# Experts in units of 256 tokens, the first layer's weights stationary and loaded for each unit

## The edit

A unit is two tiles of one expert, 256 tokens; a pass has 39 units (PASS_UNITS), 78 in all. In the first layer the weights are stationary and 256 tokens move, so that the sums come out with hidden features on partitions and are not turned. The bias b1 then lies on partitions too; it is loaded as 32 rows and turned once. The sum with its bias goes to SBUF, and ScalarE and VectorE make the high and low halves from there. `mix` keeps only the second layer's weights on chip; the first layer's are loaded for each unit, 512 KB for each half, into a ring of four.

```diff
-PASS_TILES = (B * T + E * (P - 1)) // P
-TILE_COUNT = TOP * PASS_TILES
+PAIR = 2
+UNIT = PAIR * P
+PASS_UNITS = (B * T + E * (UNIT - 1)) // UNIT
+UNIT_COUNT = TOP * PASS_UNITS
-LISTS = 14
-ROWBUFS = 12
+LISTS = 8
+ROWBUFS = 6
+LAGGING = 2
+FIRSTS = 4
...
+            def load_first(u, e):
+                if u >= FIRSTS:
+                    sp.wait_ge(h_summed, 2 * (u - FIRSTS + 1))
+                for to, part in ((first_hi, split_dram[0]), (first_lo, split_dram[1])):
+                    sp.dma_start(to[:, u % FIRSTS, :, :].bitcast(F32), part[:, bass.ds(e * CC, CC), :]
+                                 ).then_inc(first_in[u % FIRSTS], 16)
...
+            for u in range(FIRSTS):
+                load_first(u, u)
             sp.wait_ge(listed_rows, 16 * NT * TOP)
-            for s in range(LISTS):
-                load(s)
-            for s in range(LISTS, TILE_COUNT):
-                load(s)
+            for u in range(LISTS):
+                load(u)
+            for u in range(UNIT_COUNT):
+                if u + FIRSTS < UNIT_COUNT:
+                    if u == E - FIRSTS:
+                        sp.wait_ge(table_made, 1)
+                    load_first(u + FIRSTS, u + FIRSTS if u + FIRSTS < E else
+                               sp.value_load(clipped_i[0:1, u + FIRSTS:u + FIRSTS + 1], min_val=0, max_val=E - 1))
+                if u + LISTS < UNIT_COUNT:
+                    load(u + LISTS)
...
+            def high_hidden(u, half):
+                act.wait_ge(h_made, 2 * u + half + 1)
+                if u >= 2:
+                    act.wait_ge(y_summed, u - 1)
+                pair = slice(2 * half, 2 * half + 2)
+                nc.scalar.activation(h_hi[:, u % 2, pair, :].rearrange("p f n -> p (f n)"),
+                                     h[:, pair, :].rearrange("p f n -> p (f n)"), ACT.Relu).then_inc(h_hi_made, 1)
...
+            for u in range(UNIT_COUNT):
+                if u % 2 == 0:
+                    es = experts_at(dve, expert_of, u)
+                if u:
+                    finish(u - 1, before)
+                before = es[u % 2]
+                if u + 1 < UNIT_COUNT:
+                    add_bias(u + 1, es[u % 2 + 1], 0)
+                    add_bias(u + 1, es[u % 2 + 1], 1)
+                    low_hidden(u + 1, 0)
+                if u + 2 < UNIT_COUNT:
+                    low_rows(u + 2)
+                if u + 1 < UNIT_COUNT:
+                    low_hidden(u + 1, 1)
...
+            def first_layer(u):
+                pe.wait_ge(first_in[u % FIRSTS], 32 * (u // FIRSTS + 1))
+                pe.wait_ge(x_lo_made, u + 1)
                 for f in range(FO):
+                    if u >= 2 and f % 2 == 0:
+                        pe.wait_ge(h_made, 2 * (u - 2) + f // 2 + 1)
+                    for a in range(CC):
+                        last = three_products(nc, ps_h[u % 2][f // 2][:, f % 2 * UNIT:(f % 2 + 1) * UNIT],
+                                              (first_hi[:, u % FIRSTS, a, f * P:(f + 1) * P], first_lo[:, u % FIRSTS, a, f * P:(f + 1) * P]),
+                                              (x_hi[:, u % 2, a, :], x_lo[:, u % 2, a, :]),
+                                              f % 2 == 0 and a == 0, a == CC - 1)
+                    if f % 2:
+                        last.then_inc(h_summed, 1)
...
+                if u + 1 < UNIT_COUNT:
+                    first_layer(u + 1)
+                if u + 2 < UNIT_COUNT:
+                    turn_rows(u + 2)
+                second_layer(u, es[u % 2])
```

More of the change, by code:

```diff
@@ L1165, in _ @@
             sp.wait_ge(rows_turned, units(NB - 1, False) + 2)
[L1166 to L1169, removed]
+            sp.dma_start(b2_sb[:, :, :].rearrange("p e n -> p (e n)"),
+                         b2.rearrange("(a e) n -> a (e n)", a=1).broadcast_to([P, E * C])).then_inc(biases_in, 16)
             for u in range(2):
@@ L1526, in _, with units_by_expert @@
                     turn_logits(n - 1)
-def tiles_by_expert(nc, dve, step, numbers, counts, row_of, expert_of, space):
-    own, whole_i, tiles, ends, passed, expert, skipped, beyond, clipped, word = space
+def units_by_expert(nc, dve, step, numbers, counts, row_of, expert_of, space):
+    own, whole_i, units, ends, passed, expert, skipped, beyond, clipped, word = space
     tt, ts, stt = nc.vector.tensor_tensor, nc.vector.tensor_scalar, nc.vector.scalar_tensor_tensor
     steps = Steps(dve, step)
-    nc.vector.memset(clipped[:, TILE_COUNT:TILE_COUNT + 3], 0.0)
+    nc.vector.memset(clipped[:, UNIT_COUNT:UNIT_COUNT + 3], 0.0)
     for i in range(TOP):
-        at = i * PASS_TILES
+        at = i * PASS_UNITS
         nc.vector.tensor_copy(clipped[:, at:at + E], numbers[:, 0:E])
@@ L1542, in tiles_by_expert @@
     steps.done(nc.vector.tensor_copy(whole_i[:, :, :], own[:, :, :]))
-    steps.done(ts(whole_i[:, :, :], whole_i[:, :, :], P.bit_length() - 1, None, ALU.logical_shift_right))
-    steps.done(nc.vector.tensor_copy(tiles[:, :, :], whole_i[:, :, :]))
-    end, at, d = tiles, 0, 1
+    steps.done(ts(whole_i[:, :, :], whole_i[:, :, :], UNIT.bit_length() - 1, None, ALU.logical_shift_right))
+    steps.done(nc.vector.tensor_copy(units[:, :, :], whole_i[:, :, :]))
+    end, at, d = units, 0, 1
     while d < E:
@@ L1558, in tiles_by_expert @@
         steps.done(tt(out=passed[:, :, :], in0=passed[:, :, :],
-                      in1=tiles[:, i, :].unsqueeze(1).broadcast_to(table), op=ALU.mult))
+                      in1=units[:, i, :].unsqueeze(1).broadcast_to(table), op=ALU.mult))
         steps.done(nc.vector.tensor_reduce(skipped[:, :], passed[:, :, :], AX.X, ALU.add))
@@ L1572, in tiles_by_expert, with rows_landed, experts @@
     steps.done(stt(out=expert_of[:, :], in0=word[:, :], scalar=float(E), in1=nxt[0], op0=ALU.mult, op1=ALU.add))
-LISTS = 14
-ROWBUFS = 12
-XBUFS = 2
-YBUFS = 4
-LAG = 2
-EARLY_ROWS = ROWBUFS - 1
[L1581 to L1590, removed]
+LISTS = 8
+ROWBUFS = 6
+EARLY_ROWS = ROWBUFS - 1
+LAGGING = 2
+FIRSTS = 4
+MORE = PASS_UNITS - E
+def rows_landed(u):
+    early = range(PASS_UNITS, PASS_UNITS + EARLY_ROWS)
+    return 16 * PAIR * (u // ROWBUFS + 1 + len([t for t in early if t < u and t % ROWBUFS == u % ROWBUFS]))
+def experts(nc, block, slots_made, listed_rows, split_dram, w_sb, numbers, counts, biases, biases_in, rows_dram, pairs_dram,
+            list_dram, out):
     w_hi, w_lo = w_sb
@@ L1612, in experts @@
[L1612 to L1621, removed]
@@ L1622, in experts, with bank @@
-        ps_x, ps_h, ps_t, ps_y = (banks(name) for name in ("ps_rows", "ps_hidden", "ps_turned", "ps_out"))
+        def bank(name):
+            return ctx.enter_context(nc.psum_tensor(name, [P, 512], F32))
+        b1_rows, b2_sb = biases
+        b1_sb = sb("b1_turned", [P, E * FO])
+        lists = sb("lists", [P, LISTS, PAIR, WORDS], I32)
+        rows = sb("rows", [P, ROWBUFS, PAIR, 2 * C])
+        ident = sb("ident5", [P, P])
+        x_hi = sb("x_hi", [P, 2, CC, UNIT], F32R)
+        x_lo = sb("x_lo", [P, 2, CC, UNIT], F32R)
@@ new lines, in experts @@
+        h_hi = sb("h_hi", [P, 2, FO, UNIT], F32R)
+        h_lo = sb("h_lo", [P, 2, FO, UNIT], F32R)
+        h = sb("h", [P, FO, UNIT])
+        xn = sb("xn5", [P, PAIR, C])
+        y = sb("y", [P, PAIR, C])
+        first_hi = sb("first_hi", [P, FIRSTS, CC, F], F32R)
+        first_lo = sb("first_lo", [P, FIRSTS, CC, F], F32R)
+        late = sb("late", [P, EARLY_ROWS, PAIR], I32)
+        row_of = sb("row_of", [P, UNIT_COUNT], I32)
+        expert_of = sb("expert_of", [P, UNIT_COUNT], I32)
@@ new lines, in experts @@
+        clipped_i = sb("clipped_i", [P, UNIT_COUNT], I32)
+        table = h[:, :, :].rearrange("p f n -> p (f n)")
+        counted = [table[:, i * TOP * E:(i + 1) * TOP * E].rearrange("p (i e) -> p i e", e=E) for i in range(5)]
+        listed = [table[:, (2 + i) * P:(2 + i) * P + MORE] for i in range(3)]
+        space = (counted[0], counted[1].bitcast(I32), counted[2], counted[3:],
+                 table[:, FO * P:FO * P + MORE * E].rearrange("p (m e) -> p m e", e=E), *listed,
+                 table[:, P:P + UNIT_COUNT + 3], sb("word", [P, UNIT_COUNT]))
@@ L1624, in experts @@
+        ps_x = [bank(f"ps_rows{i}") for i in range(2)]
+        ps_h = [[bank(f"ps_hidden{i}_{f}") for f in range(2)] for i in range(2)]
+        ps_y = [bank(f"ps_out{i}") for i in range(2)]
         ident_made = sem("ident_made5")
+        bias_turned = sem("bias_turned")
+        bias_made = sem("bias_made")
         table_step = sem("table_step")
         table_made = sem("table_made")
-        list_in = [sem(f"list_in{u}") for u in range(LISTS // 2)]
-        gathered = [sem(f"gathered{u}") for u in range(ROWBUFS)]
+        list_in = [sem(f"list_in{i}") for i in range(LISTS)]
@@ L1629, in experts @@
+        gathered = [sem(f"gathered{i}") for i in range(ROWBUFS)]
         late_index = sem("late_index")
-        scattered = [sem(f"scattered{u}") for u in range(ROWBUFS)]
```

(161 more changed lines are left out.)

236 lines of the change are left out of this document (73 added, 163 removed).

## What the kernel has to compute

```python
logits = xf @ Wr + br
topk_w, topk_idx = jax.lax.top_k(logits, 2)
topk_w = softmax(topk_w)
h = relu(einsum('th,ehf->etf', xf, W1) + b1[:, None, :])   # 256 -> 512
y = einsum('etf,efh->eth', h, W2) + b2[:, None, :]         # 512 -> 256
out = einsum('te,eth->th', gate, y)
x = x + out
```

## Where the time went without the edit

| what | value |
|---|---|
| time, median of 3 runs | 2737.22 us (2723.94 to 2742.23) |
| profiled execution | 2724.05 us |
| its span | 2722.3 us |
| TensorE matmul busy | 2391.6 us (88%) |
| VectorE busy | 2046.2 us (75%) |
| ScalarE busy | 1581.2 us (58%) |
| GpSimd busy | 824.8 us (30%) |
| DMA | 256.02 MB, mean 94 GB/s |

### One profiled run, no edit

How to read it: one execution, slowest core, us unless ns; L and a number is a source line. 1 busy time by engine, 2 the same in 40 slices (tenths; PEclk the granted TensorE clock), 3 DMA queues, 4 the chain that set the end, 5 groups by cost and what they waited for, 6 DMA issues and landing times. The chain is left out here.

```text
span 2722.3 us, 48214 instructions
## 1 busy us (share of the span) xinstructions
PE 2391.6 (88%) x15842; PEld 1355.9 (50%) x15842; DVE 2046.2 (75%) x5000; ACT 1581.2 (58%) x2716; POOL 824.8 (30%) x1132
## 2 busy tenths in 40 slices
PE   6885799999999999999999999998777399998998
PEld 6774333333333333333333334432444179987897
DVE  3875998888989898988888898960355557765676
ACT  3663177766777776777777777777433234433443
POOL 1543011211211211211211211212155655565554
PEclk7997599999999999999999999999878689999999
DMA  3777814414324414414414514100675333323332
GB/s 145 260 261 214 116 40 63 70 45 99 59 57 62 69 47 62 71 45 62 75 41 63 85 30 65 31 30 22 218 199 165 95 98 111 106 94 98 109 109 72
DMA packets 147717, 256.02 MB, mean 94 GB/s; under 512 B 72967, under 2 KB 92041, under 8 KB 139156
## 3 DMA queue, kind: packets, MB, share of 16 engines
q1 hardware_dynamic: 114544, 164.96, 27.5%
q0 software_dynamic: 29904, 80.65, 9.1%
q10 hardware_dynamic: 3028, 7.33, 1.7%
HBM read 147.65 MB, written 107.76 MB: 94 GB/s over the span
## 5 line engine op out<-in xcount | busy, mean ns | idle before, releaser
L865 ACT ACTIVATE prob<-ps_s 128x512 f32<-128x512 f32 (+5 forms) x1620 | 1078.4, 714 | 464.4 <-PE ps_s L963 461.8
L888 DVE TENSOR_REDUCE maxes<-ps_m 128x2 f32<-128x1024 f32 x768 | 913.5, 1221 | 110.5 <-PE ps_m L1004 107.1
L963 PE MATMUL ps_s<-q_st,k_st 50*128 50x512 f32 (+3 forms) x2560 | 603.3, 408 | 77.3 <-ACT prob L865 56.3
L1004 PE MATMUL ps_m<-k_st,q_st 48*128 48x512 f32 (+3 forms) x2560 | 603.4, 443 | 76.2 <-DVE maxes L888 40.5
L814 POOL TENSOR_SCALAR_AFFINE_SELECT prob<-prob 128x256 f32<-128x256 f32 x512 | 203.2, 406 | 1340.8 <-ACT prob L865 1211.4
L984 PE MATMUL ps_o<-prob,v_sb 128*17 128x512 f32 (+3 forms) x5120 | 607.3, 547 | 1.4 <-ACT prob L865 0.7
L1004 PEld LDWEIGHTS ps_m<-k_st,q_st 48*128 48x128 f32 x2560 | 271.8, 191 | 534.5 <-DVE maxes L888 267.2
L892 DVE CUSTOM_DVE_ANT_0 junk<-ps_m,causal 128x128 f32<-128x128 f32 (+3 forms) x1024 | 453.0, 484 | 49.1 <-PE ps_m L1004 47.2
L963 PEld LDWEIGHTS ps_s<-q_st,k_st 50*128 50x128 f32 x2560 | 315.4, 188 | 296.8 <-ACT prob L865 220.2
L1741 ACT ACTIVATE h_hi<-ps_turned 128x512 fp32r<-128x512 f32 x142 | 85.0, 598 | 228.3 <-PE ps_turned L1856 158.8
L94 PE MATMUL ps_out<-experts_hi,h_lo 128*128 (+1 forms) x568 | 172.1, 303 | 0.0
(11 more groups left out here) (187 smaller groups left out, 3086.1 us busy)
## 6 DMA issues: line engine op xcount, KB each, us to landing
parts_dram<-parts SPq DMA_DIRECT2D x64, 512.0 KB, 3.8
q_st<-parts_dram SPq DMA_DIRECT2D x84, 256.0 KB, 9.0
k_st<-parts_dram SPq DMA_DIRECT2D x84, 256.0 KB, 18.6
v_dram<-v_out SPq DMA_DIRECT2D x16, 544.0 KB, 5.5
xin<-in_L_attn_x SPq DMA_DIRECT2D x16, 512.0 KB, 6.0
ffn_raw<-in_L_ffn_W POOLq DMA_DIRECT2D x32, 256.0 KB, 5.2
y_dram<-y_sb SPq DMA_DIRECT2D x64, 128.0 KB, 2.0
split_hi<-ffn_hi POOLq DMA_DIRECT2D x16, 512.0 KB, 3.2
```

The lines of the kernel that those rows point to most:

```text
L865: last_exp = nc.scalar.activation(prob[:, at:at + n, lo:TB], bank[:, 0:n, lo:TB], ACT.Exp, scale=DH ** -0.5)
L888: return nc.vector.tensor_reduce(maxes[:, 2 * pair:2 * pair + 2, qt, kc], bank[:, :, :], AX.X, ALU.max)
L963: mm = nc.tensor.matmul(ps_s[k % 2][:, i, lo:TB], k_st[half(h % 2, ROWS), w % BUFS, h // 2, kt * P:(kt + 1) * P], q_st[half(h % 2, ROWS), ...
L1004: mm = nc.tensor.matmul(ps_m[slot][:, i, 0:wide], q_st[half(i, STACK), w % BUFS, pair, qt * P:(qt + 1) * P], k_st[half(i, STACK), w % BUFS ...
```

## A guess before measuring

TensorE was taken to bound the stage from about 2190 us: 16 us saved by 78 units of 6.2 us, some 4 us given back by coarser fill and drain, so 2737 becomes 2725 us, 8 times in 10 between 2695 and 2775.

## On the chip

Slower: a run takes 3.0% more time than it did.

| what | before | after |
|---|---|---|
| time, median of 10 runs each | 2738.35 us | 2817.88 us (2810.83 to 2824.01) |
| ratio, 95% interval | 1 | 1.0295 [1.0266, 1.0324] |
| span of the profiled execution | 2722.3 us | 2801.1 us |
| mean granted TensorE clock | 0.937 | 0.924 |
| DMA | 256.02 MB | 330.13 MB |

The change made the kernel slower. The lower half of the table sorts out the 78.8 us between the two spans: the stage starts 9.2 us later, the undisturbed pace gives 21.3 us back, the losses against it grow by 90.4 us, and the tail after the last first layer grows by 0.5 us. So the new order of work does what it was built for, and something else takes four times as much.

A forecast was written before the change was run, and what follows sets the result against it.

The forecast's parts named there:

- A unit takes 6.2 us where two tiles took 7.02: Changed stage: first layer 2.86, second 2.86, row turns and switch about 0.45 us; 78 units take 483 us, not 499.
- TensorE sets the pace: From about 2190 us to the end: TensorE always busy at clock 1.00, VectorE at 73%, DMA engines at 0.33.
- the window that the forecast used: A 100 us window of the kernel before, in the changed stage: 683 matmul records, 24 to a tile, 3.51 us each.
- Coarser fill and drain: Changed stage: units of two tiles give back some 4 us of the 16 us saved.
- The loads, 169 GB/s, stay hidden: First-layer weights, 1.05 MB a unit on top of about 125 GB/s, stay hidden behind three units of prefetch.
- The strongest way to slower: Changed stage: weights and row gathers collide, 260 GB/s, 7.0 us a unit, about 2790 us; any slowdown over 1% had 0.25.

## Looking back

### Why the prediction was wrong

The main cause: GpSimd now issues its indirect transfers almost without a pause, four in 6.15 us instead of four in 7.02, and in rows of four or eight where they stood two by two. While it does so, TensorE's completion signals reach VectorE and ScalarE up to some 5 us late. They pass the hidden sums and the turned rows on late, the next unit's rows are not ready, and TensorE stands still 60 us in pauses ahead of first layers and runs 79 us at half its clock. When the row gathers of the first pass alone were taken from GpSimd and loaded by SyncE, the kernel fell from 2817.9 to 2777.6 us, all of it in that pass, where a unit took 6.28 us with the weights still loaded. And one small transfer more for every two tiles, added to the kernel before, made that kernel 110 us slower, while arithmetic on GpSimd of about twice the length in its place cost 37 us, 32 of which its own length explains.

Point by point:

- *A unit takes 6.2 us where two tiles took 7.02, and 78 of them save 16 us.* The pace was right: 6.15 us wherever nothing stops it. At that pace the steps would have been 21 us shorter than before at its own best pace.
- *TensorE sets the pace, VectorE and the DMA engines fit, so the pace carries over to the whole stage.* This is the step that failed. TensorE, VectorE and DMA were held against the unit's 6.2 us, and GpSimd was not, though the window that the forecast used had it at 57% without the 0.3 us that each transfer takes to start: 5.2 us of 7.02 then, 5.2 of 6.15 now. Even that sum would not have shown a limit, as it is below one; what it leaves out is that the transfers hold up other engines' signals. The mean step was 591.6 / 77 = 7.68 us, and the losses against the undisturbed pace grew from 28 to 118 us. The profile before had signs of it: that kernel already lost 28 us, mostly in three places, each beside or just behind a row of more than two transfers.
- *Coarser fill and drain give back 4 us.* The stage began 9.2 us later, and its tail grew by 0.5 us.
- *The loads, 169 GB/s, stay hidden, at some 0.83 of the DMA engines.* In the changed kernel no engine waited for a load, and where GpSimd issued half as much, 288 GB/s at 0.85 of the engines left TensorE busy for 99%. But the loads did cost: without them the kernel took 2777.7 us, 1.0177 of before instead of 1.0295, so some 32 us, give or take 21. The same bytes copied inside DRAM cost as much as loads into SBUF; half of the bytes lay between, within the noise of both. How this traffic adds to the pauses is not settled: the share of late signals is the same without it (137 of 273, against 133).
- *The strongest way to slower: weights and row gathers get in each other's way, only 260 GB/s flows, a unit takes 7.0 us, 2790 us in all.* This came near in size (2817.9 us were measured), and its mechanism is not the one: the DMA engines carried 288 GB/s when asked, and most of the slowdown stays without the loads.

The Trainium skill, "SBUF — State Buffer", section "Who interferes with whom", says that "DMA never contends with a compute engine" and that "PE and ACT never wait on anyone". For the ports of SBUF the runs agree: copying inside DRAM was no cheaper than loading (2807.4 against 2817.9 us). Read as a rule for a whole kernel, the second sentence does not fit the measurement, which decides: TensorE stood still 60 us here, beside transfers that GpSimd issues.

What stays open: by which path an indirect transfer holds back TensorE's signals. No run separates the making of its descriptors from the moving of them. The ends of matmuls in the trace are modelled, so a signal that was held back is not told apart from a matmul whose last results came late. In the changed kernel the order alone, with the four transfers of a unit spread evenly, was not tried; the run with arithmetic on GpSimd shows the step in the other direction, from two by two to four in a row.

### What to carry to other kernels

Count GpSimd's indirect transfers per step of the pipeline, 1.3 us each here, and set that against the shortened step before making the step shorter. Then look at how they stand in it: two by two at 0.74 of the step 17 of 422 signals were late, four in a row at 0.70 (with arithmetic between the rows) 134 of 516, and four or eight in a row at 0.85 133 of 273. When TensorE pauses and the engine that it waits for was itself idle with its input long done by the records, look at what GpSimd issues at that moment, and at the granted clock behind the pause. Row reads that need no indirection belong on another queue, as plain loads.

### What the runs showed of the hardware

- TensorE's signals are late with GpSimd's transfers and those of VectorE and ScalarE are not: 133 of 273 against 0 of 689 in the kernel after. What tells them apart is the place in a row of transfers, a row being transfers with pauses under 1 us between them. Of signals whose matmul ended during the first or second transfer of a row 9 of 707 were late, during the fourth or a later one 542 of 572. These are the sums over the two kernels and the runs without the loads, with plain loads of rows, with the extra transfer and with arithmetic in its place, and in each of the six the two shares lie as far apart: 3 of 250 and 11 of 14 before, 5 of 66 and 90 of 94 after. Sorted by the load of the DMA engines in the 6 us before, the order in the kernel after is weaker: 33% late in the lowest fifth, 68% in the highest.
- A transfer's cost on GpSimd hardly depends on its bytes: 0.95 us for 128 rows of 256 bytes, 0.98 for 128 rows of 1 KB. The Trainium skill, "DMA: Bandwidth & Descriptors", section "SWDGE vs HWDGE vs iDMA", says that for transfers from GpSimd a core of it computes the descriptors in software; a time on GpSimd that hardly goes by the bytes agrees with that.
- TensorE's own instructions came slowly too in such a stretch. At the seam of the two passes GpSimd issued ten gathers in a row (2494.6 to 2506.9 us), and single matmuls of a stream that waited for nothing in the trace came 0.7 us after the one before. The busy time of TensorE there fell to 6.6 and then 5.0 us in 10, with 41 matmul records and then 16 where a steady stretch has 87, and the granted clock was first 1.00 and then 0.50; that seam alone cost about 25 us.
